# Own semaphores for the first transfers, and the first projected groups moved up behind the last states

**Profiler page.** One profiled execution on the slowest core, in us unless ns is written; L12 is line 12 of the kernel. 1 busy time (PEld: TensorE's weight loads), 2 busy tenths in 40 slices (PEclk: granted clock), 3 DMA queues, 4 the chain that ended last, 5 costly groups with the idle time before them and its releaser, 6 DMA issues.

```text
span 483.0 us, 11357 instructions
## 1 busy us (share of the span) xinstructions
PE 298.4 (62%) x4161; PEld 208.4 (43%) x4161; DVE 337.8 (70%) x1140; ACT 252.9 (52%) x568; POOL 140.0 (29%) x132
## 2 busy tenths in 40 slices
PE   4389799875043656645999988631006877888400
PEld 3155455453022344534667756621003655666400
DVE  0025758989989877775356645799988876677884
ACT  1123233220042876776899966747054556656734
POOL 2000354446423666544000000422001136462400
PEclk9577767565755987775799989986557899999855
DMA  4533720000000011101122343300000000000033
GB/s 110 130 89 85 168 62 5 3 1 1 0 0 24 25 26 37 36 24 38 32 72 75 84 113 81 94 2 1 0 1 0 2 0 1 1 1 1 1 87 88
DMA packets 35120, 19.34 MB, mean 40 GB/s; under 512 B 3488, under 2 KB 34240, under 8 KB 35072
## 3 DMA queue, kind: packets, MB, share of 16 engines
q1 hardware_dynamic: 35072, 18.71, 15.1%
HBM read 12.04 MB, written 6.65 MB: 39 GB/s over the span
## 4 chain that ended last, share of the span: by engine, by line
DVE 27%; issue 24%; PE 22%; POOL 9%; ACT 6%; SPq 5%; DMA 5%; POOLq 0%; DVEq 0%; ACTq 0%
PE ps L1744 7%; PE ps L1754 3%; PE ps L1731 2%; PE ps L1569 2%; PE ps L1674 2%; DMA Vb<-v_scratch 2%; ACT X L892 2%; DMA x_st<-in_x_dram 1%; POOL UP L674 1%; DVE R L1330 1%; DVE HS L1180 1%; PE ps L1659 1%; POOL QK L736 1%; POOL QK L741 1%; POOL QK L734 1%
## 5 line engine op out<-in xcount | busy, mean ns | idle before, releaser
L776 ACT ACTIVATE hsT<-ps 128x32 f32<-128x32 f32 x128 | 25.2, 197 | 77.6 <-PE ps L1569 77.6
L857 ACT ACTIVATE Pb<-ps 128x1024 f32<-128x1024 f32 x64 | 61.9, 1022 | 7.0 <-PE ps L1731 6.7
L1659 PE MATMUL ps<-ident,UP 128*128 128x128 f32 x64 | 13.4, 348 | 67.8 <-issue 35.9
L1569 PE MATMUL ps<-hsT,wh_sb 128*32 128x32 f32 x1016 | 40.3, 232 | 6.2 <-ACT hsT L776 3.5
L1682 PE MATMUL ps<-wqkv_sb,uT 128*128 128x384 f32 x64 | 30.1, 607 | 22.4 <-ACT uT L799 22.4
L1659 PEld LDWEIGHTS ps<-ident,UP 128*128 128x128 f32 x64 | 8.9, 174 | 74.0 <-issue 44.8
L726 POOL TENSOR_TENSOR QK<-QK,ada 128x512 f32<-128x512 f32 x8 | 11.8, 1478 | 99.7 <-DVE QK L1315 99.6
L1569 PEld LDWEIGHTS ps<-hsT,wh_sb 128*32 128x32 f32 x1016 | 24.6, 127 | 36.3 <-ACT hsT L776 35.3
L1744 PE MATMUL ps<-Pb,Vb 128*32 128x128 f32 x1024 | 37.2, 289 | 3.7 <-DMA Vb<-v_scratch 3.2
L1209 DVE COPY x_st<-ps 128x512 f32<-128x512 f32 x32 | 22.1, 691 | 24.7 <-PE ps L1744 24.7
L1812 PEld LDWEIGHTS ps<-w_sb,Pb 128*128 128x128 f32 x256 | 31.3, 192 | 6.7 <-issue 6.7
(11 more groups left out here) (260 smaller groups left out, 800.5 us busy)
## 6 DMA issues: line engine op xcount, KB each, us to landing
v_scratch<-Vaug SPq DMA_DIRECT2D x16, 144.0 KB, 2.5
Vb<-v_scratch SPq DMA_DIRECT2D x32, 72.0 KB, 2.1
x_st<-in_x_dram SPq DMA_DIRECT2D x32, 64.0 KB, 2.7
X<-in_x_dram SPq DMA_DIRECT2D x16, 128.0 KB, 3.6
o_scratch<-ob SPq DMA_DIRECT2D x32, 64.0 KB, 2.0
out_dram<-X SPq DMA_DIRECT2D x16, 128.0 KB, 2.5
ada<-ada_scratch SPq DMA_DIRECT2D x4, 384.0 KB, 5.7
U<-o_scratch SPq DMA_DIRECT2D x8, 128.0 KB, 2.8
```

Source lines behind the costliest of these rows:

```text
L776: A.activation(hsT[par][:, s * N:(s + 1) * N], ps[:, par, s * N:(s + 1) * N], ACT.Tanh).then_inc(h_ready, 1)
L857: A.activation(Pb[par][:, 2 * hf:2 * hf + 2, :, :].rearrange("p g j q -> p (g j q)"), ps[:, bank:bank + 2, :].rearrange("p g c -> p (g c)" ...
L1569: ins = mm(ps[c:c + 32, par, s * N:(s + 1) * N], wh_sb[:, c:c + 32], rhs, start=False, stop=s == STEPS - 1, skip_group_check=True)
L1659: ins = turn(ps[:, bank, k * P:(k + 1) * P], UP[par][:, k, 0:D], ident[:, :])
```

**Timings so far.**

| | us |
|---|---|
| median of 3 runs | 484.74 (482.97 to 485.15) |
| the profiled execution, its own time | 485.04 |
| its span in the profile | 483.0 |
| busy: PE, DVE, ACT, POOL | 298.4, 337.8, 252.9, 140.0 |
| granted TensorE clock, mean share of full | 0.776 |
| PE's wait for b_rows before its product of cond | 2.0 |
| median landing of a transfer into x_st, from its issue | 2.7 |
| busy of DVE and POOL from 122 to 165 us (43 us) | 38.13, 17.41 |
| busy of DVE, ACT and POOL from 165 to 230 us (65 us) | 47.51, 46.20, 33.25 |

**Task.**

```python
def step(prev_h, xw_t):
    return tanh(prev_h @ Wh + xw_t)
x = x + scan(step, cond, x @ Wx + b)           # 128 serial steps
ada = cond @ w_ada + b_ada                     # six chunks of 128
xn = layer_norm(logmap0(x))
xm = expmap0(xn * (1 + sc_msa) + sh_msa)
q = _to_heads(plin(xm, w_q, b_q))              # k and v alike
# attention, output projection, mobius_add, feed-forward: not touched
```

**Modification.** At the start each of cond, Wx, Wh and b gets a semaphore of its own and is issued from ACT's queue instead of SP's; b goes to one row of a cleared tile instead of to all rows. The ada weights and their bias get their own semaphore (`ada_w`), and PE and DVE wait for that one where they waited for all weights; the wait for all weights moves to the first transpose of w_f1. POOL makes the identity first. PE transposes cond ahead of x.

Behind the states DVE no longer runs the last norm chain, the centring of the last two groups and the last clip chains by themselves: the first group is projected directly behind the last states, and the chains' links are taken three or two at a time between the operations of groups 0 and 1 (norm), 2 and 4 (clips). ACT does the centring of the last two groups, with the sign of LB turned. POOL clips groups 0 and 1 before it modulates groups 4 and 5, and modulates groups 6 and 7 between the projected groups 1 and 2. The loops of DVE, ACT and POOL over pairs are written out; PE's stay.

```diff
-        rnn_w = sem("rnn_w")
+        cond_in, wx_in, wh_in, b_in, ada_w = (sem(n) for n in ("cond_in", "wx_in", "wh_in", "b_in", "ada_w"))
         all_w = sem("all_w")
...
         pool_first = sem("pool_first")
+        b_cleared = sem("b_cleared")
         pool_chain = sem("pool_chain")
...
             yield from link(E.tensor_tensor(LA[:, at], row(12), row(15), ALU.mult))
-            E.tensor_tensor(LB[:, at], LA[:, at], mean, ALU.mult).then_inc(ready, 1)
+            E.scalar_tensor_tensor(LB[:, at], LA[:, at], -1.0, mean, ALU.mult, ALU.mult).then_inc(ready, 1)
...
             load_steps(0, 0)
-            sp.dma_start(wx_sb[:, :], Wx).then_inc(rnn_w, 16)
-            sp.dma_start(cond_sb[:, :], cond).then_inc(rnn_w, 16)
-            sp.dma_start(wh_sb[:, :], Wh).then_inc(rnn_w, 16)
-            sp.dma_start(b_rows[:, :], b.unsqueeze(0).broadcast_to([P, D])).then_inc(rnn_w, 16)
             load_steps(1, 1)
-            sp.dma_start(wada_sb[:, :], w_ada).then_inc(all_w, 16)
-            sp.dma_start(bada[:, :], b_ada.unsqueeze(0).broadcast_to([N, 6 * D])).then_inc(all_w, 16)
+            sp.dma_start(wada_sb[:, :], w_ada).then_inc(ada_w, 16)
+            sp.dma_start(bada[:, :], b_ada.unsqueeze(0).broadcast_to([N, 6 * D])).then_inc(ada_w, 16)
             for dst, bias in ((bo, b_o), (b2, b_f2), (bqkv[:, 0:D], b_q), (bqkv[:, D:2 * D], b_k), (bqkv[:, 2 * D:3 * D], b_v)):
...
             G.memset(ident[:, :], 0.0).then_inc(pool_chain, 1)
+            G.memset(b_rows[:, :], 0.0).then_inc(b_cleared, 1)
+            pool.wait_ge(pool_chain, 1)
+            G.affine_select(out=ident[:, :], in_=ident[:, :], compare_op=ALU.not_equal, fill=1.0, base=0,
+                            pattern=[[-1, P]], channel_multiplier=1).then_inc(pool_chain, 1)
             G.memset(first_row[:, :], 0.0).then_inc(pool_first, 1)
             pool.wait_ge(pool_first, 1)
-            G.memset(first_row[0:1, :], 1.0).then_inc(pool_const, 1)
+            G.memset(first_row[0:1, :], 1.0).then_inc(pool_first, 1)
+            pool.wait_ge(pool_chain, 2)
+            G.tensor_copy(ident16[:, :], ident[:, :]).then_inc(pool_const, 1)
             G.memset(Vaug[:, :, :, :], 1.0).then_inc(pool_const, 1)
-            G.memset(ones[:, :], 1.0).then_inc(pool_chain, 1)
             for i in range(2):
...
                 G.memset(Vb[i][:, :], 0.0).then_inc(pool_const, 1)
-            pool.wait_ge(pool_chain, 2)
-            G.affine_select(out=ident[:, :], in_=ident[:, :], compare_op=ALU.not_equal, fill=1.0, base=0,
-                            pattern=[[-1, P]], channel_multiplier=1).then_inc(pool_chain, 1)
-            pool.wait_ge(pool_chain, 3)
-            G.tensor_copy(ident16[:, :], ident[:, :]).then_inc(pool_const, 1)
...
                 run(centre1.link(G.tensor_tensor(U0[par][:, :, :], tiles(cols(X1, j, GW)), per_tile(LA, j), ALU.mult)))
-                G.tensor_tensor(U0[par][:, :, :], U0[par][:, :, :], per_tile(LB, j), ALU.subtract).then_inc(u0_done, 1)
+                G.tensor_tensor(U0[par][:, :, :], U0[par][:, :, :], per_tile(LB, j), ALU.add).then_inc(u0_done, 1)
...
-            pair(0)
-            pair(1)
-            pool.wait_ge(ln_ready, GROUPS // 2 - 1)
-            for u in range(2):
-                centre(GROUPS - 4 + u, u)
-                modulate(GROUPS - 4 + u, u, u0_done, GROUPS - 3 + u)
-                square(GROUPS - 4 + u, u)
             def clip_u(j, par, pair):
...
+            pair(0)
+            pair(1)
             for u in range(2):
                 clip_u(u, u, 0)
+            pair(2)
+            project(0, 0, 1)
+            project(1, 1, 1)
             for u in range(2):
                 modulate(GROUPS - 2 + u, u, u0_last, u + 1)
-            project(0, 0, 1)
-            project(1, 1, 1)
-            with pool.Fori(1, GROUPS // 2 - 1) as i:
-                for u in range(2):
-                    project(2 * i + u, u, i + 1)
+            for j in range(2, GROUPS - 2):
+                project(j, j % 2, j // 2 + 1)
             project(GROUPS - 2, 0)
...
             A = nc.scalar
+            act.dma_start(cond_sb[:, :], cond).then_inc(cond_in, 16)
+            act.dma_start(wx_sb[:, :], Wx).then_inc(wx_in, 16)
+            act.wait_ge(b_cleared, 1)
+            act.dma_start(b_rows[0:1, :], b.unsqueeze(0)).then_inc(b_in, 16)
+            act.dma_start(wh_sb[:, :], Wh).then_inc(wh_in, 16)
...
+            act.wait_ge(all_w, (10 + ROWG + CHUNKS) * 16)
             act.wait_ge(w1T_ps, 1)
...
+            def centred_u(j, par):
+                act.wait_ge(ln_ready, GROUPS // 2)
+                act.wait_ge(u_stored, j - 1)
+                for k in range(TILES):
+                    n = slice(TILES * j + k, TILES * j + k + 1)
+                    ins = A.activation(U0[par][:, k, :], X1[:, j * GW + k * D:j * GW + (k + 1) * D], ACT.Identity, scale=LA[:, n], bias=LB[:, n])
+                ins.then_inc(u0_last, 1)
             copy_uT(0, 0, 0, uT_ps, qkv_ps, 0, uT_copied)
-            for u in range(2):
-                square_u(GROUPS - 2 + u, u, U1, u_stored, uss_done, squ_done)
-            project(0, 0)
-            project(1, 1)
-            with act.Fori(1, GROUPS // 2 - 1) as i:
-                for u in range(2):
-                    project(2 * i + u, u)
-            project(GROUPS - 2, 0)
-            project(GROUPS - 1, 1, last=True)
+            for j in range(GROUPS):
+                project(j, j % 2, last=j == GROUPS - 1)
+                if j == 1:
+                    for u in range(2):
+                        centred_u(GROUPS - 2 + u, u)
+                if j == 2:
+                    for u in range(2):
+                        square_u(GROUPS - 2 + u, u, U1, u_stored, uss_done, squ_done)
             copy_d(GROUPS - 2, 2)
...
                 all_rows = {0: 5, 1: 6}
-                dve.wait_ge(all_w, (12 + ROWG + CHUNKS) * 16)
+                dve.wait_ge(ada_w, 32)
                 for half, bank in all_rows.items():
...
             def clip_pair(i):
                 for u in range(2):
                     sum_u(2 * i + u, u, squ_done, uss_done)
+                    yield
                 clip1.start(i)
                 dve.wait_ge(uss_done, 2 * i + 2)
-                run(clip_factors(bass.ds(PAIRW * i, PAIRW), PAIRW, clip1, ru_ready))
-            def pair(i, last=False, next_xT=True):
+                yield from clip_factors(bass.ds(PAIRW * i, PAIRW), PAIRW, clip1, ru_ready)
+            def norm_pair(i):
+                ln1.start(i)
+                yield from ln_coefficients(V, bass.ds(PAIRW * i, PAIRW), PAIRW, XN[0], ln1, ln_ready)
+            def pair(i):
                 states(2 * i + 1, 1, i + 1)
-                if not last:
-                    copy_xT(2 * i + 3)
-                ln1.start(i)
-                run(ln_coefficients(V, bass.ds(PAIRW * i, PAIRW), PAIRW, XN[0], ln1, ln_ready))
-                if not last:
-                    if next_xT:
-                        copy_xT(2 * i + 4)
-                    states(2 * i + 2, 0, i + 2)
-                if not (isinstance(i, int) and i == 0):
-                    if last:
-                        front_pair()
-                    clip_pair(i - 1)
-            def front_pair():
-                dve.wait_ge(ln_ready, GROUPS // 2)
-                for par in range(2):
-                    at = (GROUPS - 2 + par)
-                    dve.wait_ge(u_stored, GROUPS - 3 + par)
-                    run(front1.link(V.tensor_tensor(U0[par][:, :, :], tiles(cols(X1, at, GW)), per_tile(LA, at), ALU.mult)))
-                    V.tensor_tensor(U0[par][:, :, :], U0[par][:, :, :], per_tile(LB, at), ALU.subtract).then_inc(u0_last, 1)
+                copy_xT(2 * i + 3)
+                run(norm_pair(i))
+                if i < GROUPS // 2 - 2:
+                    copy_xT(2 * i + 4)
+                states(2 * i + 2, 0, i + 2)
+                if i:
+                    run(clip_pair(i - 1))
...
             add_ada()
-            pair(0)
-            with dve.Fori(1, GROUPS // 2 - 2) as i:
+            for i in range(GROUPS // 2 - 1):
                 pair(i)
-            pair(GROUPS // 2 - 2, next_xT=False)
-            pair(GROUPS // 2 - 1, last=True)
+            states(GROUPS - 1, 1, GROUPS // 2)
...
                                     bqkv[:, :].rearrange("p (a d) -> p a d", a=3), ALU.add).then_inc(t_done, 1)
+                    yield
...
                 hs, tot = HS[:, 0:NH], HS[:, NH:]
-                run(hd.link(V.reduce_sum(hs, SQT[:, :, :, :].rearrange("p a k (h d) -> p (a k h) d", d=HD), AX.X)))
-                run(hd.link(V.reduce_sum(tot, hs.rearrange("p (a h) -> p a h", h=H), AX.X)))
+                yield from hd.link(V.reduce_sum(hs, SQT[:, :, :, :].rearrange("p a k (h d) -> p (a k h) d", d=HD), AX.X))
+                yield from hd.link(V.reduce_sum(tot, hs.rearrange("p (a h) -> p a h", h=H), AX.X))
                 V.tensor_scalar(HS[:, :], HS[:, :], EPS2, None, ALU.max).then_inc(hs_ready, 1)
+                yield
```

(49 more changed lines are left out.)

**After the run.** New time over old: 0.9705, so faster.

The changed kernel takes 469.21 us (median of 4 runs, 468.29 to 473.01), beside 484.35 us for the kernel before in the same comparison (4 runs, 482.97 to 485.15): a ratio of 0.9705, 95% interval 0.9647 to 0.9764. The prediction was 466.5 us in a range of 460 to 473. The profiled execution of the changed kernel took 469.46 us.

What follows compares the result with a forecast made beforehand. The prediction took PE's wait behind all weights at the start and DVE's work from states to projections as the limits: 484.7 - 7 (start) - 11 (passage), stated as 466.5 us, range 460 to 473.

Steps and rivals of the forecast that it cites:

- The start: From the first recurrence steps to the third group's transposes on PE: 7 us saved, the recurrence and ada chain shifting as a block.
- 9.7 us of waiting: At the start: PE's 7.71 us stop at the ada product plus first steps about 2 us sooner; not all of it stays.
- SP's list of issues: At the start: third group's steps issued at about 20.1 to 22 us, landing about 3 us later, transposes from 25.
- The passage: From last states to projected groups, where DVE is the limit: 26.1 - 8 - 7 = 11 us saved.
- 26.1 us of DVE time projects nothing: Behind the last states before the change: norm chain, centring and clip chains on DVE, 10.75 + 8.96 + 6.43 us.
- The chains: DVE's norm and clip links laid between operations of four projected groups: 16 us of links and sums left, 8 hidden.
- POOL stretches some of them: In the passage: small DVE operations stretch to about 1 us while POOL runs, costing 3 us.
- All that isn't a link: In the passage: 2 us of waiting for the first products and 2 us for ACT's new work, the centring.
- some 2 us in which DVE waits for ACT: In each of the four projected groups that take links: waiting time of DVE where links could hide.
- The way to the other side: Passage: some 65 woven links at 1 us each collide with POOL; kernel ends near 490 us; chance of slower 0.02.

**Why the prediction was right, and where its sum was off.**

**What made the kernel 15.1 us faster.** Two things that add. PE no longer stops for 7.7 us at the ada product behind transfers that it doesn't need: with the start of the change alone the kernel took 477.81 us against 483.07, and the last states are added at 106.2 us there, and at 105.8 in the changed kernel, instead of 113.1. And DVE no longer runs its last norm and clip chains by themselves: with the new passage alone the kernel took 475.16 us against 483.07, and the way from the last states to group 5, the sixth of the eight groups, took 67.5 us there, and 68.05 in the changed kernel, instead of 75.8.

**The start was sized at 7 us and gave 7.3 in the trace.** The reasoning was that 9.7 us of waiting go, but that SP's list of issues then sets when the third group's input can arrive, near 25 us. It arrived at 25.4, and the chain of waits of the kernel after is SP's issues up to that point. One detail was off: the first step came at 9.47 instead of 10.95 us, 1.5 us sooner where 2 were expected. Another difference belongs to this one trace and not to the change: the four issues of the third group's steps took 3.08 us in it instead of 1.92, but with the start alone, in the same order, they took 1.92 us again and the group's transposes began at 24.73. So the 7.3 is one trace's figure: in the five traces that have this start the last states are added at 105.8 to 106.8 us, 6.3 to 7.3 us sooner than before. The ada semaphore alone, on the old queues and in the old order, already gave 5.0 us. The Trainium skill says of queues in general ("Trainium Kernel Development and Optimization", section "Key Constraints") that issuing from several engines only saves the sequencer's issue time. The trace agrees as far as it goes: the four issues that moved to ACT let SP's list reach the steps at 20.35 us instead of 22.02.

**The passage was sized at 11 us and gave 7.8.** The step "26.1 us of DVE time projects nothing" was right. What comes back was put at 15 us and is 18.4 (75.82 - 26.14 = 49.68 against 68.05). Its terms:

- The chains: the prediction had 16 us of links and sums, 8 of them hidden, and 3 us more because POOL stretches some of them, so 11 us of cost. With the links left out the passage is 10.2 us shorter, so the sum was near; its parts were not. The links take 23.0 us without the sums. 14 of the 75 take 13.0 us instead of the 2.4 they take at 0.17 each: 10.6 us of stretch where the prediction had 3. With POOL's work beside them made narrow, 2 stretched ones are left and the passage is 7.3 us shorter. And more was hidden than 8: 20.6 us of operations left out shorten the passage by 10.2, so 10.4 us of them had cost nothing. The two errors work against each other, so it is partly luck that the sum came near.
- All that isn't a link: the prediction had 2 us for the first products and 2 for ACT's new work, 4 us; without the links 8.2 are left (57.88 us, less 2.24 for the states and 47.44 for the five groups before). This is the term that was mis-sized. In that kernel group 0 takes 2.3 us more than before, because DVE waits for each of its products; the centring on ACT costs group 2 about 2.5 us (an estimate from the end of the last bias addition); another 1.1 us there are the sums of squares, which the prediction had counted with the links, and the one operation left in the place of the chain; 1.1 us are an operation of the projection that POOL's modulation stretches from 0.27 to 1.34 us; and 1.2 us stand in groups 1, 3 and 4 and in the first wait. Group 1 took 8.7 us before and group 2 9.4, beside engines that had little else to do; the prediction took that pace for given.

The split between the two terms holds only in this order, with the links taken out first, as they fill the same waits. From group 0 to group 5 DVE waits 10.3 us in the kernel without links, 3.6 in the changed one and 7.5 in the kernel before. In the changed kernel it doesn't wait at all in group 2, so the centring costs nothing there that the trace shows. No run left out the centring and kept the links.

Two readings of the trace of before were off, and it could have shown both. The prediction gave each of the four groups that take links some 2 us in which DVE waits for ACT; in that trace groups 0, 1, 2 and 4 have 1.0, 0.6, 1.3 and 2.1 us, 5.0 together where 8 were to be hidden. And it allowed 3 us of stretch where 7 operations of the same chains already took 7.15 us instead of 1.2, 6.0 us of stretch, four of them here:

```profile
131.01 1.15 DVE L1090 TENSOR_SCALAR S<-USS 128x8 f32<-128x8 f32 x1
...
132.28 1.24 DVE L434 TENSOR_SCALAR S<-S 128x8 int32<-128x8 int32 x1
...
146.63 1.00 DVE L435 TENSOR_TENSOR S<-S 128x8 f32<-128x8 f32 x1
147.67 1.08 DVE L436 TENSOR_TENSOR S<-S 128x8 f32<-128x8 f32 x1
```

**How far the sum was off.** The prediction's own terms, 484.7 - 7 - 11, give 466.7 us and not the 466.5 that it states. From there to 469.2 it is 2.5 us: the passage gave 3.2 us less than the 11, the start 0.3 more than the 7, and before itself read 0.4 lower in this comparison (484.35 against 484.74).

**The way to the other side did not come.** The fear was that 65 links at 1 us each would bring the kernel to 490 us. Of the 75 links only 14 were stretched, because POOL has nothing to do from 106.96 us, behind the squares of group 5, to 120.50, and 37 of the 53 operations of the norm chain run before it returns, at 0.17 to 0.20 us:

```profile
120.50 1.08 POOL L667 TENSOR_TENSOR Tq<-Tq,HS 128x512 f32<-128x512 f32 x1 [13.54 <-DVE HS L1179]
```

That fear's own terms, 484.7 - 7 + 65 - 26, give 516.7 us, and 7.5 us of waits in the groups don't bring that down to 490.

**The laying between is most of the passage's gain.** With the chains run whole ahead of the same groups, the kernel took 473.61 us, 4.4 us above the changed one, and its passage 74.45 us, 6.4 more. The rest of the change in the passage (centring on ACT, groups 0 and 1 clipped earlier) is then worth 75.82 - 74.45 = 1.4 us.

**What to carry to other kernels.**

Give each first consumer a semaphore for its own inputs, and then look at the issuing queue: once the false wait is gone, the order of issues decides, so what is needed next should be issued ahead of what is needed late. A long chain of tiny operations is worth laying into the waits of the stage behind it, but price its links with what the neighbours do at that moment, not by their duration in an idle stretch. And what work moved to an engine "with room" costs depends on the place in its list where it lands and on what the waiting engine has to do meanwhile: 3.2 us on ACT stand in front of the squares that DVE needs. In the changed kernel DVE was busy with links and waited for nothing; with the links left out it waited 3.0 us, some 2.5 of them for this work.

**What the runs showed of the hardware.**

DVE's small operations were stretched by POOL, and to POOL's own end. The kernel after, DVE and POOL in the third group (two answers of the timeline, one engine each; first DVE):

```profile
140.43 1.19 DVE L436 TENSOR_TENSOR S<-S 128x8 f32<-128x8 f32 x1
141.54 0.55 DVE L1157 TENSOR_TENSOR Tq<-ps,bqkv 128x384 f32<-128x384 f32 x1
142.01 0.95 DVE L437 SCALAR_TENSOR_TENSOR S<-S 128x8 f32<-128x8 f32 x1
143.00 1.19 DVE L438 SCALAR_TENSOR_TENSOR S<-S 128x8 f32<-128x8 f32 x1
```

```profile
140.34 1.26 POOL L630 TENSOR_TENSOR U<-U,ada 128x512 f32<-128x512 f32 x1
141.68 1.26 POOL L631 TENSOR_TENSOR X<-U,ada 128x512 f32<-128x512 f32 x1
142.90 1.26 POOL L630 TENSOR_TENSOR U<-U,ada 128x512 f32<-128x512 f32 x1
```

Each of the three link operations ends within 0.03 us of the POOL operation it met (141.62 and 141.60, 142.96 and 142.94, 144.19 and 144.16), and so do all 14 stretched ones; the bias addition, which has one input in PSUM, takes 0.55 us beside POOL and without it. So a link that starts while a POOL operation runs costs the rest of that operation, 0.57 to 1.19 us here. One that starts first is not held: with the chains run whole, a link began at 143.26 us, 0.02 us ahead of a POOL operation of 1.28 us, and took 0.17 us. The Trainium skill describes it so ("SBUF — State Buffer", section "Who interferes with whom": a DVE instruction with two SBUF inputs contends with a GpSimd instruction that reads SBUF, one in a two-port mode contends with GpSimd too, and the other side is blocked for the whole instruction). The traces agree: 14 operations at 0.93 us with POOL's wide operations, 2 with the narrow ones.

One more number: in the kernel after, the four loads of b_f1, 0.5 KB each, occupy SP for 4.45 us, from 10.54 to 14.99, more than the first eight loads of the steps, 64 KB each, took to issue (3.72 us); in the other seven traces these four issues take 3.5 to 4.6 us. They stand in front of the third group's input, in the list that bounds the start.
